# Graph attention layer on one core: the left rows added by VectorE, the leaky ReLU split into v and relu(-0.8 v)

**Profiler page.** One profiled execution on the slowest core, in us unless ns is written; L12 is line 12 of the kernel. 1 busy time (PEld: TensorE's weight loads), 2 busy tenths in 40 slices (PEclk: granted clock), 3 DMA queues, 4 the chain that ended last, 5 costly groups with the idle time before them and its releaser, 6 DMA issues.

```text
span 1162.8 us, 35908 instructions
## 1 busy us (share of the span) xinstructions
PE 1106.3 (95%) x9359; PEld 882.3 (76%) x9359; DVE 1085.9 (93%) x1466; ACT 951.0 (82%) x2396; POOL 841.7 (72%) x879
## 2 busy tenths in 40 slices
PE   5779999999999999999999999999999999999985
PEld 4648777778777787777877777877778777777764
DVE  6559999999999999999999999999999999999978
ACT  2548888888888888888888888888888888888894
POOL 6377777777777777777777777777777777777572
PEclk9889999999999999999999999999999999999998
DMA  8777666666666766666666666666666666767613
GB/s 206 239 222 196 189 186 186 188 185 189 185 185 187 188 188 185 186 188 185 187 189 184 185 188 185 189 186 187 184 188 187 188 181 190 185 188 188 159 54 111
DMA packets 220974, 213.52 MB, mean 184 GB/s; under 512 B 32765, under 2 KB 193796, under 8 KB 220682
## 3 DMA queue, kind: packets, MB, share of 16 engines
q0 software_dynamic: 40320, 109.96, 34.7%
q1 hardware_dynamic: 180005, 100.86, 31.4%
q10 hardware_dynamic: 461, 0.40, 0.1%
HBM read 200.39 MB, written 11.47 MB: 182 GB/s over the span
## 4 chain that ended last, share of the span: by engine, by line
PE 83%; ACT 5%; issue 4%; DVE 4%; DMA 2%; SPq 1%; POOL 1%; ACTq 0%; DVEq 0%; POOLq 0%
PE ps_w L592 32%; PE ps_u L564 14%; PE ps_u L568 11%; PE ps_sT L538 8%; PE ps_z L557 7%; PE ps_q L549 7%; PE ps_q L580 4%; ACT acc L708 1%; DVE stats L965 1%; ACT onehotT L690 1%; POOL attr L373 1%; ACT right L639 1%; ACT acc L711 1%; DMA attr<-chunk_rows,chunk_at 1%; DMA line<-step_lines 1%
## 5 line engine op out<-in xcount | busy, mean ns | idle before, releaser
L392 POOL DMA_INDIRECT xg<-gather_rows,srcT x832 | 787.1, 946 | 268.4 <-issue 206.0
L592 PE MATMUL ps_w<-onehot,ex 128*128 128x128 f32 x3328 | 422.2, 280 | 3.6 <-ACT acc L711 3.5
L592 PEld LDWEIGHTS ps_w<-onehot,ex 128*128 128x128 f32 x3328 | 388.8, 192 | 41.7 <-issue 41.6
L904 DVE TENSOR_TENSOR_SCAN ps_F<-line,B,ps_sT 128x512 f32<-128x512 bf16 x208 | 266.1, 1279 | 1.6 <-DMA line<-step_lines 0.9
L915 DVE TENSOR_TENSOR_SCAN B<-line,ps_F 128x512 f32<-128x512 bf16 x208 | 251.1, 1207 | 0.0
L568 PEld LDWEIGHTS ps_u<-right,onehotT 128*128 128x128 bf16 x2496 | 158.0, 98 | 120.3 <-issue 119.9
L564 PE MATMUL ps_u<-xg,ident 128*128 128x512 f32 x416 | 215.0, 599 | 1.8 <-issue 1.8
L704 ACT ACTIVATE onehot<-ps_q,ones 128x512 f32<-128x512 f32 x208 | 143.1, 688 | 70.5 <-PE ps_q L549 69.7
L568 PE MATMUL ps_u<-right,onehotT 128*128 x2496 | 174.9, 220 | 0.0
L928 DVE TENSOR_TENSOR ex<-ps_z,xg 128x512 f32<-128x512 f32 x208 | 143.8, 692 | 25.7 <-ACT ps_z L685 20.3
L708 ACT ACTIVATE acc<-ps_w 128x768 f32 x208 | 167.1, 803 | 0.2
(11 more groups left out here) (183 smaller groups left out, 865.4 us busy)
## 6 DMA issues: line engine op xcount, KB each, us to landing
attr<-edge_attr_in SPq DMA_DIRECT2D x832, 64.0 KB
line<-step_lines SPq DMA_DIRECT2D x208, 128.0 KB
xg<-gather_rows,srcT POOLq DMA_INDIRECT x832
gather_rows<-acc SPq DMA_DIRECT2D x12, 512.0 KB, 8.5
edge<-step_lines SPq DMA_DIRECT2D x202, 4.0 KB
acc<-x_in SPq DMA_DIRECT2D x6, 448.0 KB, 7.0
xg<-x_in SPq DMA_DIRECT2D x6, 448.0 KB, 3.7
out<-attr SPq DMA_DIRECT2D x6, 448.0 KB, 3.0
```

The costliest lines, as they stand in the source:

```text
L392: pool.indirect_dma_start(out=xg[:, k % SLOTS, i, :], out_offset=None, in_=rows_dram, in_offset=bass.IndirectOffsetOnAxis(ap=srcT[:, k * W ...
L592: last = nc.tensor.matmul(columns, ex[:, (k - 1) % 2, c, i, :], onehot[:, (k - 1) % 3, i, :], start=(i == 0), stop=(i == WIDE - 1), skip_g ...
L904: V.tensor_tensor_scan(ps_F[:, :], line[:, k % LINES, 0:GE], ps_sT[:, :], B[:, (k - 1) % 3, GE - 1:GE], ALU.add, ALU.max).then_inc(F_ok, 1)
```

**Starting point.**

- median of 3 runs: 1167.25 us
- the profiled execution: 1164.57 us, span 1162.8 us
- PE busy: 1106.3 us (95%)
- DVE busy: 1085.9 us (93%)
- ACT busy: 951.0 us (82%)
- POOL busy: 841.7 us (72%)
- granted TensorE clock: 0.986 of full speed
- chain that ended last: PE 83%, ACT 5%, issue 4%, DVE 4%
- 832 turns into ps_sT (L538): 128.4 us busy
- 416 products of xg with the identity (L564): 215.0 us busy
- 208 passes for s (L908, VectorE): 141.9 us busy

**Computes.**

```python
hl = x @ Wl.T + bl
hr = x @ Wr.T + br
s = (hl[src] + hr[dst]) * alpha                  # alpha: 100000 x 128
s = jnp.where(s >= 0, s, 0.2 * s)
smax = segment_max(s, dst)
e = jnp.exp(s - smax[dst])
att = e / segment_sum(e, dst)[dst]
x = layernorm(x + segment_sum(x[src] * att, dst))
```

**Change tried.** VectorE adds the left rows of xg to u in place (PSUM), in place of TensorE's product with the identity. The pass that made s is gone: v is double-buffered, ScalarE makes lift = relu(-0.8 v), single-buffered, and TensorE turns both v and lift into ps_sT, accumulating there, so that v + relu(-0.8 v) = s arises. In the body of each engine the order is another. The bias of the one-hots' ReLU is the constant 1.0 and no longer the tile ones.

```diff
...
         srcT = sb("srcT", [P, PAIRS], i32)
         onehot = sb("onehot", [P, 3, WIDE, P])
         onehotT = sb("onehotT", [P, 2, WIDE * P], bf16)
-        v = sb("v", [P, WIDE * D])
-        s = sb("s", [P, 2, WIDE, D])
+        v = sb("v", [P, 2, WIDE, D])
+        lift = sb("lift", [P, WIDE, D])
         B = sb("B", [P, 3, GE])
         z = sb("z", [P, 2, GE])
...
@@ -531,12 +531,24 @@
 
             def body(k):
                 if has(k + 1):
-                    pe.wait_ge(s_ok, k + 2)
+                    pe.wait_ge(v_ok, k + 2)
                     if k >= 0:
                         pe.wait_ge(z_ok, k + 1)
+                    for h, part in ((0, v[:, (k + 1) % 2, :, :]), (1, lift)):
+                        if h == 1:
+                            pe.wait_ge(lift_ok, k + 2)
+                        for i in range(WIDE):
+                            last = nc.tensor.matmul(ps_sT[:, i * P:(i + 1) * P], part[:, i, :], ident[:, :],
+                                                    start=(h == 0 and i == 0), stop=(h == 1 and i == WIDE - 1),
+                                                    is_transpose=True, skip_group_check=True)
+                    last.then_inc(sT_ps, 1)
+                if has(k):
+                    pe.wait_ge(z_ok, k + 1)
+                    if k >= 1:
+                        pe.wait_ge(msg_ok, k)
                     for i in range(WIDE):
-                        last = nc.tensor.transpose(ps_sT[:, i * P:(i + 1) * P], s[:, (k + 1) % 2, i, :], ident[:, :])
-                    last.then_inc(sT_ps, 1)
+                        last = nc.tensor.transpose(ps_z[:, i * D:(i + 1) * D], z[:, k % 2, i * P:(i + 1) * P], ident[:, :])
+                    last.then_inc(z_ps, 1)
                 if has(k + 3) or has(k - 1):
                     numbers = regs(EngineType.PE, step_pe[32:33, k + 3, :], (BLOCKS - 1,) * 4 + ((WIDE - 1) * P,) * 4)
                     at, place = numbers[0:4], numbers[4:8]
@@ -549,35 +561,20 @@
                         last = nc.tensor.matmul(ps_q[:, i * P:(i + 1) * P], edge[:, j, i * P:(i + 1) * P], node[:, :],
                                                 start=(i == 0), stop=(i == WIDE - 1), skip_group_check=True)
                     last.then_inc(q_ps, 1)
-                if has(k):
-                    pe.wait_ge(z_ok, k + 1)
-                    if k >= 1:
-                        pe.wait_ge(msg_ok, k)
-                    for i in range(WIDE):
-                        last = nc.tensor.transpose(ps_z[:, i * D:(i + 1) * D], z[:, k % 2, i * P:(i + 1) * P], ident[:, :])
-                    last.then_inc(z_ps, 1)
                 if has(k + 3):
-                    u, j = ps_u[(k + 3) % 2], (k + 3) % SLOTS
+                    u = ps_u[(k + 3) % 2]
                     if k >= -1:
                         pe.wait_ge(v_ok, k + 2)
-                    pe.wait_ge(rows_in[j], 64 * ((k + 3) // SLOTS + 1))
-                    nc.tensor.matmul(u[:, :], ident[:, :], xg[:, j, :, D:ROW], start=True, stop=False)
                     pe.wait_ge(ohT_ok, k + 4)
                     for i in range(WIDE):
                         for h in range(3):
                             last = nc.tensor.matmul(u[:, i * D:(i + 1) * D], onehotT[:, (k + 3) % 2, i * P:(i + 1) * P],
                                                     right[:, bass.ds(at[i], 1), h, :].rearrange("p a d -> p (a d)"),
-                                                    start=False, stop=(i == WIDE - 1 and h == 2))
+                                                    start=(i == 0 and h == 0), stop=(i == WIDE - 1 and h == 2),
+                                                    skip_group_check=True)
                     last.then_inc(u_ps, 1)
-                if has(k + 4):
-
-                    j = (k + 4) % EDGES
-                    pe.wait_ge(edge_in[j], 16 * ((k + 4) // EDGES + 1))
-                    if k >= 0:
-                        pe.wait_ge(oh_ok, k + 1)
-                    elif k >= -3:
-                        pe.wait_ge(ohT_ok, k + 4)
-                    nc.tensor.matmul(ps_q[:, :], nodeT[:, :], edge[:, j, :], start=True, stop=True).then_inc(qT_ps, 1)
+                if k == STEPS - 1:
+                    opening(0)
                 if has(k - 1):
                     if k == STEPS:
                         opening(1)
@@ -592,8 +589,15 @@
                             last = nc.tensor.matmul(columns, ex[:, (k - 1) % 2, c, i, :], onehot[:, (k - 1) % 3, i, :],
                                                     start=(i == 0), stop=(i == WIDE - 1), skip_group_check=True)
                     last.then_inc(sums_ps, 1)
-                if k == STEPS - 2:
-                    opening(0)
+                if has(k + 4):
+
+                    j = (k + 4) % EDGES
+                    pe.wait_ge(edge_in[j], 16 * ((k + 4) // EDGES + 1))
+                    if k >= 0:
+                        pe.wait_ge(oh_ok, k + 1)
+                    elif k >= -3:
+                        pe.wait_ge(ohT_ok, k + 4)
+                    nc.tensor.matmul(ps_q[:, :], nodeT[:, :], edge[:, j, :], start=True, stop=True).then_inc(qT_ps, 1)
 
             for k in range(-4, STEPS + 1):
                 body(k)
@@ -683,12 +687,18 @@
 
                     act.wait_ge(e_ok, k + 1)
                     nc.scalar.activation(ps_z[:, :], ps_z[:, :], ACT.Exp).then_inc(e2_ok, 1)
-                if has(k + 4):
-                    act.wait_ge(qT_ps, k + 5)
-                    if k >= -2:
-                        act.wait_ge(u_ps, k + 3)
-                    nc.scalar.activation(onehotT[:, (k + 4) % 2, :], ps_q[:, :], ACT.Relu, bias=ones[:, 0:1], scale=-1.0)\
-                        .then_inc(ohT_ok, 1)
+
+                    act.wait_ge(q_ps, k + 1)
+                    if k >= 3:
+                        act.wait_ge(sums_ps, k - 2)
+                    nc.scalar.activation(onehot[:, k % 3, :, :].rearrange("p i n -> p (i n)"), ps_q[:, :], ACT.Relu,
+                                         bias=1.0, scale=-1.0).then_inc(oh_ok, 1)
+                if has(k + 2):
+                    act.wait_ge(v_ok, k + 3)
+                    if k >= -1:
+                        act.wait_ge(sT_ps, k + 2)
+                    nc.scalar.activation(lift[:, :, :].rearrange("p i d -> p (i d)"),
+                                         v[:, (k + 2) % 2, :, :].rearrange("p i d -> p (i d)"), ACT.Relu, scale=SLOPE - 1.0)                        .then_inc(lift_ok, 1)
                 if has(k - 1):
 
                     col, new, at, rest = places[k - 1]
@@ -697,12 +707,12 @@
                     for c in range(2):
                         nc.scalar.activation(ps_w[:, c, bass.ds(at, 1)], ps_w[:, c, bass.ds(at, 1)], ACT.Identity,
                                              bias=had[:, c, :]).then_inc(fixed, 1)
-                if has(k + 1):
-                    act.wait_ge(q_ps, k + 2)
-                    if k >= 2:
-                        act.wait_ge(sums_ps, k - 1)
-                    nc.scalar.activation(onehot[:, (k + 1) % 3, :, :].rearrange("p i n -> p (i n)"), ps_q[:, :], ACT.Relu,
-                                         bias=ones[:, 0:1], scale=-1.0).then_inc(oh_ok, 1)
+                if has(k + 4):
+                    act.wait_ge(qT_ps, k + 5)
+                    if k >= -2:
+                        act.wait_ge(u_ps, k + 3)
+                    nc.scalar.activation(onehotT[:, (k + 4) % 2, :], ps_q[:, :], ACT.Relu, bias=1.0, scale=-1.0)\
+                        .then_inc(ohT_ok, 1)
                 if has(k - 1):
                     act.wait_ge(fixed, 2 * k)
                     nc.scalar.activation(acc[:, :, bass.ds(rest, (WIDE - 1) * P)], ps_w[:, :, P:WIDE * P], ACT.Copy)\
@@ -903,21 +913,11 @@
 
                     V.tensor_tensor_scan(ps_F[:, :], line[:, k % LINES, 0:GE], ps_sT[:, :],
                                          B[:, (k - 1) % 3, GE - 1:GE], ALU.add, ALU.max).then_inc(F_ok, 1)
-                if has(k + 1):
-                    dve.wait_ge(v_ok, k + 2)
-                    V.scalar_tensor_tensor(out=s[:, (k + 1) % 2, :, :].rearrange("p i d -> p (i d)"),
-                                           in0=v[:, :], scalar=SLOPE, in1=v[:, :],
-                                           op0=ALU.mult, op1=ALU.max).then_inc(s_ok, 1)
-                if has(k):
                     dve.wait_ge(F_ok, k + 1)
                     if k >= 2:
                         dve.wait_ge(gap_ok, k - 1)
                     V.tensor_tensor_scan(B[:, k % 3, ::-1], line[:, k % LINES, GE:0:-1], ps_F[:, ::-1], -BIG,
                                          ALU.add, ALU.max).then_inc(B_ok, 1)
-                    dve.wait_ge(B_ok, k + 1)
-                    if k >= 2:
-                        dve.wait_ge(z_ps, k - 1)
-                    V.tensor_tensor(z[:, k % 2, :], ps_sT[:, :], B[:, k % 3, :], ALU.subtract).then_inc(z_ok, 1)
                 if has(k - 1):
                     if k == STEPS:
                         for c in range(EARLY):
```

(27 more changed lines are left out.)

**Outcome.** The edit cost 11.2% of the run time.

| | before | after |
|---|---|---|
| median | 1166.43 us (10 runs, 1164.03 to 1175.3) | 1298.08 us (10 runs, 1294.33 to 1301.17) |
| the profiled execution | 1164.57 us, span 1162.8 | 1295.88 us, span 1293.6 |
| PE busy | 1106.3 us (95%) | 1085.0 us (84%) |
| DVE busy | 1085.9 us (93%) | 1088.3 us (84%) |
| ACT busy | 951.0 us (82%) | 1026.7 us (79%) |

The changed kernel is slower: ratio 1.112, 95% interval 1.1096 to 1.1144, 132 us more. No engine is busy for notably longer except ScalarE (76 us more), and ScalarE too is less busy as a share. So the time is in waits.

What follows compares the result with a forecast made beforehand. The prediction took a closed loop from z through eight turns, scans, ex and add to bound the step: 5.73 us, 0.74 us over 4.99, times 208 steps 154 us more; likeliest 1320 us, range 1280 to 1365.

Steps and rivals of the forecast that it cites:

- The loop, said to be 5.73 us: Edge loop: z, hand-over, eight turns, hand-over, forward scan, B, ex and add close a loop of 5.73 us, 0.74 over 4.99.
- The cover that ex and v gave before: VectorE before the change: ex and v between z and the next forward scan, about 1.3 us covering 0.63 us of turns.
- VectorE idle 0.7 us before each forward scan, TensorE before the turns: Edge loop: VectorE should stand idle about 0.7 us before every forward scan, and TensorE before the turns.
- VectorE's work unchanged: VectorE in a step: s (some 0.68 us) is swapped for the add into u (0.69 us), no change in work.
- TensorE 0.4 us a step less: TensorE in a step: loses the 1.02 us copy of left rows, gains four turns of 0.63 us, 0.4 us less.
- ScalarE 0.65 us more, its exponentials only just in time: ScalarE: extra pass about 0.65 us, work under 5 us; exponentials come shortly before ex wants them, which might add a little.
- The way to the other side, 1142 us by VectorE's floor of 4.87 us: Edge loop: v hides the eight turns, TensorE's saved 0.4 us counts down to VectorE's floor; 6% for over 1% faster.

**Why the prediction was right, and where its terms were off.**

The prediction said slower, 1320 us (1280 to 1365); 1298.08 us were measured. The main cause of the outcome is the one it named: VectorE's new order puts z last but one, so that only v covers the eight turns which the next forward scan waits for, and z, turns, scans, ex and add close to a loop of 5.64 us where a step took 5.00. With z alone moved back behind the backward scan the kernel took 1198.5 us, which is 100 of the 132 us; with the order kept and the turned scores in two PSUM banks it took 1228.07 us, 70 us less. The two runs take away the same wait, so their gains overlap. The other 32 us stay when z is moved back: there VectorE's own chain is 5.16 us a step.

- **The loop, said to be 5.73 us.** Measured 5.64. The term that was mis-sized is the eight turns: twice the 0.63 us of a group of four was taken, 1.26 us. The two groups overlap: the second starts 0.46 us after the first, and all eight take 1.06 us from first start to last end. The hand-overs were 0.15 and 0.09 us (said: 0.1 and 0.05), the dependent backward scan started 1.33 us after the forward one (said: 1.31), the rest was as said. (The cover that ex and v gave before, said to be about 1.3 us, was 1.2 us by their starts; the sum does not use it.) Summed: 0.68 + 0.15 + 1.06 + 0.09 + 1.33 + 1.13 + 0.59 + 0.59 = 5.62 us. The turns were 0.20 us too long in the sum and the hand-overs 0.09 us too short, so that part of the first error was cancelled by the second. 0.09 us a step (5.73 less 5.64) times 208 are 19 of the 22 us by which the prediction was too high.
- **VectorE idle 0.7 us before each forward scan, TensorE before the turns.** Right: 151.7 us and 164.9 us over 208 steps, 0.73 and 0.79 us a step.
- **VectorE's work unchanged.** Right: 1085.9 and 1088.3 us; the add in PSUM takes 689 ns.
- **TensorE 0.4 us a step less.** Wrong, without effect on the time. The sum took off the 1.02 us copy of the left rows and put on 0.63 us of turns, and had no term for the other products becoming slower. The busy time fell from 4.95 to 4.85 us a step (397.37 us in 80.2 steps, 345.47 in 71.2). The twelve one-hot products that the identity product had preceded went from 0.83 to 1.16 us a step. Their instructions need register operations (46 ns each in the trace), and before, TensorE's sequencer began on those 1.2 us ahead of the first product, while the 1.02 us identity product and others still ran. With the 0.59 us register load moved out of the way the products took 0.83 us again, and the kernel 1298.81 us.
- **ScalarE 0.65 us more, its exponentials only just in time.** Its pass takes 0.62 us, but its busy time rose only by 0.37 us a step (344.41 us in 80.2 steps, 331.70 in 71.2), mostly since the two one-hot passes with a constant for bias take 587 and 597 ns where they took 688 and 672. It was not on the path of the changed kernel: with the pass cut to a sixteenth of its columns the kernel took 1293.27 us. That the exponentials might add a little did not show: in the step of the timeline they ended at 609.27 and ex started at 610.01 us, and all waits of ex for them were 3.6 us. But in the runs that shortened the loop (four turns left out: 1249.95 us; two banks: 1228.07 us) ex waited for them, and a loop over two steps through ScalarE took over at 5.32 to 5.41 us. The waits put it down to this loop that leaving out half the turns gave 48 us and not the 91 expected; no run shortened ScalarE's part in those two kernels, so this is read from their traces and not shown by an edit.
- **The way to the other side, 1142 us by VectorE's floor of 4.87 us.** That floor belonged to the old neighbours. Its condition did not hold: v (0.68 us) stood beside 1.06 us of turns and did not hide them. And with the turns well covered (z moved back) the step was 5.16 us, VectorE's own chain: the forward and the backward scan, the backward scan and z, and the add and v now stand side by side and depend on each other, and of these the two new pairs (the two scans; the add and v) start 0.13 and 0.18 us further apart than the same operation and an independent neighbour do (1.31 against 1.18 us, 0.78 against 0.60). So even with the wait gone that order stays 2.7% slower than the kernel before.

The Trainium skill says that VectorE's reported end includes the acknowledged write, while the next instruction may begin to fetch when the one ahead has finished executing (Perfetto Trace Analysis, DVE / Act Engine Instruction). The trace agrees: independent neighbours overlap by 0.07 to 0.1 us in the record, those that wait for the result do not.

What stays open: an order with the add between z and ex, so that v does not follow it directly, would by the starts above give a step of 4.98 us (5.16 less 0.18), an estimate that holds only if no other loop takes over; it was not tried. Nor was it shown what part of the 0.78 us from add to v is the wait and what the access to PSUM. The other moves of the change, in the orders of TensorE and ScalarE, were not undone one by one.

**What to carry to other kernels.**

When work is moved between two nearly full engines, draw the loop through the single buffers first: here the one bank ps_sT ties z, the turns and the scan, and every operation between the scans and z on VectorE lengthens the loop, while one behind z covers the turns. Count the turns that must fit under the cover by their pipelined length (1.06 us for eight here, not twice 0.63), and try to keep dependent VectorE operations apart by an independent one (0.13 to 0.18 us a pair here). Once a loop is opened, look for the next one (here over two steps through ScalarE) before crediting the whole gain.

**What the runs showed of the hardware.**

- A TensorE that is busy 99.9% need not be the limit. With z moved back it was busy 399.58 of 400 us; with the register load ahead of the turns its busy time fell to 353.80 us (about 369 with the products into ps_q at L600 that have no record in that trace) in the same step of 5.16 us, and the kernel took the same time (1198.5 and 1199.85 us). One-hot products of 219 to 227 ns each fill the record when they start 0.13 us apart as well as when they start 0.06 us apart. The Trainium skill warns of this number: matmul busy share is no good measure of how near TensorE is to its roofline (Trainium Kernel Development and Optimization, Best Practices); here too it misled.
- Where TensorE's sequencer loads registers sets how fast the products addressed by them follow. Moving the 0.59 us load ahead of the turns took the same twelve one-hot products from 1.16 to 0.83 us a step in the changed kernel, and from 1.60 to 0.97 us with z moved back. Neither kernel became faster by it.
- Two VectorE operations over 128x512 start further apart when the second needs the result of the first: forward and backward scan 1.31 us against 1.18 us for scan and an independent pass, add and v 0.78 us against 0.60 us.
- A constant as the bias of a ScalarE pass over 128x512 saves 101 ns (688 to 587) and 75 ns (672 to 597) against a tile of one column. The Trainium skill puts a pointer operand at about 93 ns (ScalarE: Activation LUTs, What ACT_TABLE_LOAD costs); the traces agree roughly.
